# One-hot table layout, place of the bias add, parameter loads, DRAM row order, gather ring and tile count in a two-block macaron transformer kernel

### Which function is being tuned?

```python
x = L0_attn_x                                   # (4, 1024, 128) float32
x = x + 0.5 * ffn0(layernorm(x))                # experts 128 -> 512 -> 128, top 2 of 8, then a layernorm
x = x + attn0(layernorm(x))                     # RoPE
x = x + 0.5 * ffn0(layernorm(x))
x = x + 0.5 * ffn1(layernorm(x))                # top 2 of 8, 1024 places per expert, later tokens dropped
x = x + attn1(layernorm(x))                     # low-rank q, k, v, causal
x = x + 0.5 * ffn1(layernorm(x))

# ffn1: sort the 8192 (token, expert) pairs by expert, gather, two products, scatter back
offsets = arange(N) - starts[bin_ids]
valid = offsets < capacity
xb = zeros((E * capacity + 1, hs)).at[slot].set(xf[src])
h = gelu(einsum('ecf', xb, w1)); y = einsum('ech', h, w2)
out = zeros((T, hs)).at[src].add(flat_w[order][:, None] * yv) + bias

# ffn0: the same sum over all experts, weighted, with exact gelu, b1 and b2, then
_layernorm(out + hidden_states, ln_w, ln_b)
```

### What was edited?

The one-hot tables are laid out as pairs of groups, with the two groups of a pair innermost, instead of 16 groups innermost. `places` and `starts`, which they are compared with, hold 2 copies instead of 16. The scaled bias is added to `x` behind the tile loop, after the last scatter but one, instead of ahead of it. Four loads come first and twelve other parameters are loaded behind the first stage's weights; the fills of attention tiles run at the start of VectorE's program. A partition's 32 tokens lie next to each other in the DRAM tables of tokens and results. The gather ring has eight places and the result ring keeps four. ffn0 runs 39 tiles with loop bodies of eight tiles.

```diff
-TILES = (-(-(2 * T + E * (TS - 1)) // (TS * 4)) * 4, E * CAPACITY // TS)
+TILES = (2 * T // TS + E - 1, E * CAPACITY // TS)
-BODY = (4, 8)
+BODY = (8, 8)
-X_RING = 4
+X_RING = 8
+Y_RING = 4
...
-        places = sb("places", [P, P, HOT], BF16)
-        starts = sb("starts", [P, HALVES, HOT], BF16)
+        places = sb("places", [P, P, 2], BF16)
+        starts = sb("starts", [P, HALVES, 2], BF16)
...
-        hot_place = xnT[:].bitcast(BF16).rearrange("p (h c g) -> p h c g", h=HOT_CHUNKS, g=HOT)
+        hot_place = xnT[:].bitcast(BF16).rearrange("p (h g c u) -> p h g c u", h=HOT_CHUNKS, c=P, u=2)
...
-        both = work[:].rearrange("p (t k d) -> p t k d", t=NT, k=2)
+        both = work[:].rearrange("p (k t d) -> p k t d", k=2, t=NT)
...
-            rows = xd.rearrange("(t p) d -> p t d", p=P)
+            rows = xd.rearrange("(p t) d -> p t d", t=NT)
...
+            if s.k == 0:
+                small = [(lnw[:], ins["lnw"].partition_broadcast(P)),
...
+                for dst, par in small:
+                    sp.dma_start(dst, par).then_inc(par_in, 16)
...
-                    rows = yd[k * T + j * BLK:k * T + (j + 1) * BLK, :].rearrange("(t p) d -> p t d", p=P)
-                    sp.dma_start(both[:, j * TPB:(j + 1) * TPB, k, :], rows).then_inc(gathered[j], 16)
+                    rows = yd[k * T:(k + 1) * T, :].rearrange("(p t) d -> p t d", t=NT)
+                    sp.dma_start(both[:, k, j * TPB:(j + 1) * TPB, :],
+                                 rows[:, j * TPB:(j + 1) * TPB, :]).then_inc(gathered[j], 16)
...
+            first = [(consts[:], ins["consts"]), (rw[0][:], ins["rw0"]), (rw[1][:], ins["rw1"]),
+                     (rb[:], ins["rb"].partition_broadcast(P))]
+            for dst, src in first:
+                act.dma_start(dst, src).then_inc(consts_in, 16)
...
-                moving = hot_tables(s)[1][:, h, :, :, :].rearrange("p a c g -> p (a c) g")
                 for g in range(HOT):
-                    mm = nc.tensor.matmul(ps[:, 5, 0:2 * s.halves], hot_place[:, h, :, g], moving[:, :, g],
+                    mm = nc.tensor.matmul(ps[:, 5, 0:2 * s.halves].rearrange("p (a c) -> p a c", a=2),
+                                          hot_place[:, h, g // 2, :, g % 2],
+                                          hot_tables(s)[1][:, h, :, g // 2, :, g % 2],
                                           start=(h == 0 and g == 0), stop=(h == HOT_CHUNKS - 1 and g == HOT - 1))
...
+            pe.wait_ge(par_in, 16 * N_SMALL)
             for g in range(HB):
                 turn(g)
...
             pe.wait_ge(c_ready, 1)
-            pe.wait_ge(par_in, 16 * N_SMALL)
...
+            v.memset(vall[:, :, :, VW - 1:VW], 1.0)
+            v.memset(vr[:], 0.0)
+            v.memset(ks[64:P, :, :], -1.0)
+            v.memset(qs[64:P, :, :], 0.0)
+            dve.wait_ge(consts_in, 16 * N_FIRST)
...
-                    v.tensor_tensor(one[:, h, :, :], starts[:, 0:w, :], bcast(half[:, g], 1, w),
+                    v.tensor_tensor(one[:, h, :, :, :], bcast(starts[:, 0:w, :], 1, pairs), own(half, w),
                                     ALU.is_equal).then_inc(s.one_ready, 1)
-                    v.tensor_tensor(hot_place[:, h, :, :], places[:], bcast(place[:, g], 1, P), ALU.is_equal)
+                    v.tensor_tensor(hot_place[:, h, :, :, :], bcast(places[:], 1, pairs), own(place, P), ALU.is_equal)
                     dve.wait_ge(s.one_ready, HOT_CHUNKS * s.ffns + h + 1)
-                    v.tensor_tensor(halves[:, h, 0, :, :], one[:, h, :, :], bcast(number[:, g], 1, w),
+                    v.tensor_tensor(halves[:, h, 0, :, :, :], one[:, h, :, :, :], own(number, w),
                                     ALU.mult).then_inc(s.hot_ready, 1)
...
-                dve.wait_ge(s.xn_act, NB * (s.k + 1))
-                v.scalar_tensor_tensor(x[:], bcast((lnb if s.L == 0 else ffn_bias)[:], 1, NT), 0.5, x[:],
-                                       ALU.mult, ALU.add)
...
+                r = (s.tiles - 2) % Y_RING
+                dve.wait_ge(y_out[r], 32 * (s.y0[r] + len(range(r, s.tiles - 1, Y_RING))))
+                dve.wait_ge(s.xn_act, NB * (s.k + 1))
+                link(v.scalar_tensor_tensor(x[:], bcast((lnb if s.L == 0 else ffn_bias)[:], 1, NT), 0.5, x[:],
+                                            ALU.mult, ALU.add))
```

More of the change, by code:

```diff
@@ L178, in __init__, with earlier @@
             before = [int(q[3]) for q in stages[:k] if q.startswith("ffn")]
-            self.ring0 = sum(TILES[q] // X_RING for q in before)
-            self.w0 = [sum(TILES[q] // SHARE[q] // W_SLOTS[q] for q in before if w < W_SLOTS[q])
-                       for w in range(max(W_SLOTS))]
+            def earlier(ring, counts):
+                return [sum(len(range(r, counts[q], ring[q])) for q in before if r < ring[q]) for r in range(max(ring))]
+            self.x0 = earlier((X_RING, X_RING), TILES)
+            self.y0 = earlier((Y_RING, Y_RING), TILES)
+            self.w0 = earlier(W_SLOTS, [n // share for n, share in zip(TILES, SHARE)])
+            self.bodies = -(-self.tiles // self.body)
         else:
@@ L241, in engine_loop, with places_of @@
     return loop
+def places_of(s, i, last):
+    return s.tiles - i * s.body if last else s.body
 def bcast(ap, axis, n):
@@ L295, in build @@
         place, half = sb("place", [P, 2 * NT], BF16), sb("half", [P, 2 * NT], BF16)
-        hot_place = xnT[:].bitcast(BF16).rearrange("p (h c g) -> p h c g", h=HOT_CHUNKS, g=HOT)
+        hot_place = xnT[:].bitcast(BF16).rearrange("p (h g c u) -> p h g c u", h=HOT_CHUNKS, c=P, u=2)
         def hot_tables(s):
             n = s.halves
-            return (work_bf[:, 4 * NT * n:6 * NT * n].rearrange("p (h c g) -> p h c g", c=n, g=HOT),
-                    work_bf[:, 0:4 * NT * n].rearrange("p (h a c g) -> p h a c g", a=2, c=n, g=HOT))
+            return (work_bf[:, 4 * NT * n:6 * NT * n].rearrange("p (h g c u) -> p h g c u", h=HOT_CHUNKS, c=n, u=2),
+                    work_bf[:, 0:4 * NT * n].rearrange("p (h a g c u) -> p h a g c u", h=HOT_CHUNKS, a=2, c=n, u=2))
         lane = lane_t[:, 0:1]
@@ L316, in build @@
         xs = work[:, 3072:3072 + X_RING * 2 * D].rearrange("p (s h d) -> p s h d", s=X_RING, h=2)
-        ys = work[:, 4096:4096 + X_RING * 2 * D].rearrange("p (s h d) -> p s h d", s=X_RING, h=2)
-        both = work[:].rearrange("p (t k d) -> p t k d", t=NT, k=2)
+        ys = work[:, 5120:5120 + Y_RING * 2 * D].rearrange("p (s h d) -> p s h d", s=Y_RING, h=2)
+        both = work[:].rearrange("p (k t d) -> p k t d", k=2, t=NT)
         z = xn
@@ L362, in build @@
         xs_in = [sem(f"xs_in{r}") for r in range(X_RING)]
-        y_out = [sem(f"y_out{r}") for r in range(X_RING)]
+        y_out = [sem(f"y_out{r}") for r in range(Y_RING)]
         gathered = [sem(f"gathered{j}") for j in range(NB)]
@@ L482, in sp_ffn @@
                     weights(w, w)
+            if s.k == 0:
+                small = [(lnw[:], ins["lnw"].partition_broadcast(P)),
+                         (lnb[:], ins["lnb"].partition_broadcast(P)),
+                         (ffn_bias[:], ins["ffn_bias"].partition_broadcast(P)),
+                         (trig[:], ins["trig"]), (wqkv[:], ins["wqkv"]), (bqk[:], ins["bqk"]),
+                         (bv[:], ins["bv"].partition_broadcast(P)), (bo[:], ins["bo"].partition_broadcast(P)),
+                         (wo[0][:], ins["wo0"]), (wo[1][:], ins["wo1"]), (wd[:], ins["wd"]), (wu[:], ins["wu"])]
+                for dst, par in small:
+                    sp.dma_start(dst, par).then_inc(par_in, 16)
+                assert len(small) == N_SMALL
             def body(i, first, last):
-                if last:
-                    return
-                for q in range(s.share - 1, s.body, s.share):
+                for q in range(s.share - 1, places_of(s, i, last), s.share):
                     n, w = i * (s.body // s.share) + q // s.share, (q // s.share) % s.w_slots
+                    if last and n + s.w_slots >= s.tiles // s.share:
+                        return
                     sp.wait_ge(s.y_ready, i * s.body + q + 1)
                     weights(n + s.w_slots, w)
-            bodies(engine_loop(sp), s.tiles // s.body, body)
-            for r in range(X_RING):
-                sp.wait_ge(y_out[r], 32 * (s.ring0 + s.tiles // X_RING))
+            bodies(engine_loop(sp), s.bodies, body)
+            for r in range(Y_RING):
+                sp.wait_ge(y_out[r], 32 * (s.y0[r] + len(range(r, s.tiles, Y_RING))))
             for j in range(NB):
                 for k in range(2):
-                    rows = yd[k * T + j * BLK:k * T + (j + 1) * BLK, :].rearrange("(t p) d -> p t d", p=P)
-                    sp.dma_start(both[:, j * TPB:(j + 1) * TPB, k, :], rows).then_inc(gathered[j], 16)
+                    rows = yd[k * T:(k + 1) * T, :].rearrange("(p t) d -> p t d", t=NT)
+                    sp.dma_start(both[:, k, j * TPB:(j + 1) * TPB, :],
```

(77 more changed lines are left out.)

### What did one profiled run look like?

The page is one execution under the profiler, slowest core; times in us unless marked ns, Lnnn a source line. Parts: engine busy times, 40 slices in busy tenths (PEclk is TensorE's granted clock), DMA queues, the critical chain, the costliest instruction groups (busy, mean ns, idle before and its releaser), DMA issues.

```text
span 2559.6 us, 78465 instructions
## 1 busy us (share of the span) xinstructions
PE 2102.0 (82%) x32780; PEld 1447.7 (57%) x32780; DVE 1532.8 (60%) x2745; ACT 1379.3 (54%) x2884; POOL 760.0 (30%) x895
## 2 busy tenths in 40 slices
PE   3877268999999999994977158849999999995874
PEld 2676223555555555552866147724777777774774
DVE  6200588888888888866000840067777777767103
ACT  3333264777777777773433332244666666674221
POOL 0677331111000000001777137722011101100774
PEclk7899678999999999995999569976999999997997
DMA  4455421011011011002555313233111111111224
GB/s 123 143 170 163 105 72 60 30 33 34 30 33 34 30 34 33 30 12 78 182 162 144 86 52 85 68 102 97 44 46 45 44 44 45 45 31 50 66 83 131
DMA packets 149861, 185.60 MB, mean 73 GB/s; under 512 B 38656, under 2 KB 109216, under 8 KB 149408
## 3 DMA queue, kind: packets, MB, share of 16 engines
q1 hardware_dynamic: 128896, 140.71, 18.1%
q0 software_dynamic: 18432, 37.79, 5.5%
q10 hardware_dynamic: 2208, 2.43, 0.3%
HBM read 133.66 MB, written 41.94 MB: 69 GB/s over the span
## 4 chain that ended last, share of the span: by engine, by line
PE 60%; POOL 15%; DVE 11%; issue 7%; DMA 4%; ACT 2%; SPq 1%; ACTq 0%; POOLq 0%; DVEq 0%
PE ps L867 33%; PE ps L945 14%; POOL results L1020 8%; POOL work L1011 7%; PE ps L763 3%; PE ps L775 3%; PE ps L736 3%; DMA work<-tokens_in,token_of 2%; DVE x L1338 1%; PE ps L888 1%; DVE rowmax L1426 1%; DVE xn L1352 1%; DVE xn L1347 1%; DVE sums L1141 1%; DMA work<-results 1%
## 5 line engine op out<-in xcount | busy, mean ns | idle before, releaser
L656 ACT ACTIVATE work<-ps 128x512 f32<-128x512 f32 (+3 forms) x1792 | 909.3, 553 | 365.6 <-PE ps L867 354.0
L1426 DVE TENSOR_REDUCE rowmax<-ps 128x1 f32<-128x1024 f32 (+7 forms) x1024 | 978.5, 987 | 184.1 <-PE ps L867 171.8
L867 PE MATMUL ps<-qs,ks 128*32 128x512 bf16 (+3 forms) x7168 | 642.7, 357 | 0.1
L867 PE MATMUL ps<-ks,qs 96*32 96x512 bf16 (+3 forms) x7168 | 602.1, 365 | 10.0 <-DVE rowmax L1426 6.3
L945 PE MATMUL ps<-work,vr 128*32 128x256 f32 (+1 forms) x7424 | 601.9, 351 | 1.7 <-ACT osb L644 1.4
L1066 POOL TENSOR_TENSOR mp<-mf,nil 8x128 bf16<-8x128 f32 x128 | 57.2, 447 | 1143.3 <-DVE mf L1434 1143.3
L1011 POOL DMA_INDIRECT work<-tokens_in,token_of x288 | 291.8, 1013 | 349.2 <-DVE token_of L1280 262.7
L867 PEld LDWEIGHTS ps<-qs,ks 128*32 128x32 bf16 x7168 | 257.5, 96 | 121.9 <-ACT work L656 4.9
L867 PE MATMUL ps<-cbf 128*32 128x128 bf16 x4096 | 321.1, 221 | 0.0
L945 PEld LDWEIGHTS ps<-work,vr 128*32 128x32 f32 x7424 | 254.0, 109 | 112.9 <-issue 11.4
L1020 POOL DMA_INDIRECT results<-work,row_of x288 | 284.4, 988 | 90.2 <-issue 83.7
(11 more groups left out here) (182 smaller groups left out, 1587.5 us busy)
## 6 DMA issues: line engine op xcount, KB each, us to landing
wts<-in_experts SPq DMA_DIRECT2D x80, 578.0 KB, 3.8
qs<-q_parts SPq DMA_DIRECT2D x128, 144.0 KB
ks<-k_parts SPq DMA_DIRECT2D x384, 48.0 KB
work<-results SPq DMA_DIRECT2D x64, 256.0 KB, 5.3
tokens_in<-xn SPq DMA_DIRECT2D x8, 1024.0 KB, 5.1
wts<-in_experts SPq DMA_DIRECT2D x16, 512.0 KB, 3.7
q_parts<-parts SPq DMA_DIRECT2D x48, 128.0 KB, 2.4
k_parts<-parts SPq DMA_DIRECT2D x48, 128.0 KB, 2.4
```

Source lines behind the costliest of these rows:

```text
L656: nc.scalar.activation(ws[:, kt, hf * BLK + lo:(hf + 1) * BLK], ps[:, g % 3, lo:BLK], ACT.Exp, scale=s.scale).then_inc(s.exp_done, 1)
L867: mm = nc.tensor.matmul(ps[own, bank, c0:c1], weights[:, own], moving, start=start, stop=stop, skip_group_check=True)
L1426: return v.tensor_reduce(rowmax[:, (r + 2) % RING, q:q + 1], wide, AX.X, ALU.max)
```

### How fast was the old version?

| what | value |
|---|---|
| time, median of 3 runs | 2570.4 us (2569.3 to 2575.73) |
| profiled execution, its own time | 2561.46 us |
| span of the profiled execution | 2559.6 us |
| PE busy | 2102.0 us (82%) |
| DVE busy | 1532.8 us (60%) |
| ACT busy | 1379.3 us (54%) |
| POOL busy | 760.0 us (30%) |
| chain of work that ended last | PE 60%, POOL 15%, DVE 11%, issue 7%, DMA 4%, ACT 2% |

### What happened to the run time?

Run time went down by 2.2%.

| what | before | after |
|---|---|---|
| time, median (range) | 2571.06 us (2569.3 to 2575.73) | 2515.78 us (2513.58 to 2516.26) |
| ratio to before, 95% interval | | 0.9781 (0.9764 to 0.9798) |
| profiled execution, its own time | 2561.46 us | 2513.58 us |
| span of the profiled execution | 2559.6 us | 2511.7 us |

The kernel became 55.3 us faster by the medians; 2517 us had been forecast. The traces are read against the 47.9 us.

A forecast was written before the change was run, and what follows sets the result against it. The ffn tile loops were taken as bound by GpSimd's gathers and scatters. Tile 10, tables 30, start 5, bias 4 and reads 4 us sum to 53 us, so 2517 us, between 2500 and 2543 us 8 times in 10.

The forecast's parts named there:

- the layout: Table matmuls ahead of the loop take about half the time: 9 us less per ffn0 stage, about 6 per ffn1, 30 us.
- The feared loss: VectorE at a third of its speed on two-element rows: some 12 us more a stage, about 2590 us; chance of slower 0.03.
- the missing tile: Tile loop of the two ffn0 stages: one tile fewer saves 5.1 us each, 10 us in all.
- the ring: Tile loops of the ffn stages: eight places for gathered rows let picks run ahead without shortening the loop.
- The step on it: Bias moved behind the loop: gathers no longer held, 3 us four times; most given back at the final issue, 4 us counted.
- The earlier start: Kernel start: the first matmul no longer waits for the last parameter, and routing starts about 5 us earlier.
- longer contiguous reads of the results: Reads of the results behind the loop: about 1 us gained a stage, 4 us.

### Why the forecast came out right, and which of its steps did not

The main cause of the gain is the table layout. The kernel went from 2571.1 to 2515.8 us, and with the old layout put back alone it took 2547.7 us: 31.9 us of the 55.3 us. The forecast gave the layout 30 us, on the ground that TensorE's table products ended long after VectorE had written the tables, and that products with two groups side by side would take half the time. Both held. The windows of the kernel before and of the changed one, over matmuls of the third stage (stretch, length, busy PE, PEld, DVE, ACT, POOL, granted clock, DMA share, GB/s), first the kernel before:
```profile
1179.80:1198.90 19.10, 19.09 (x64) 9.30 (x64) 8.96 (x13) 4.09 (x3) 0.00 (x0) 0.50 0.37 124
```
and the changed one, its first and its last chunk of 16 products:
```profile
1157.90:1160.20 2.30, 2.26 (x16) 1.95 (x16) 2.30 (x3) 1.34 (x1) 0.00 (x0) 0.50 0.00 0
1165.60:1167.00 1.40, 1.34 (x16) 1.13 (x16) 1.18 (x4) 0.00 (x0) 0.00 (x0) 1.00 0.04 12
```
At the same granted clock of 0.50, which is 1.2 GHz, a product takes 298 ns with a step of 32 bytes between the columns it reads (16 bf16 groups innermost) and 141 ns with a step of 4 bytes (two groups innermost). Of this little is due to the table's four columns less: with the old layout put back alone a product of the same width took 291 ns. The Trainium skill's page "SBUF — State Buffer", in the note on cachelines under "Door 1: The DMA port swizzle", says that each access that crosses to a new line of 16 bytes pays a penalty, and that two or more consecutive accesses to one line run at full bandwidth; by that rule every column paid before and none does now. The two product times agree with it. The page gives no size for the penalty. The operand that is loaded ahead of a product changed its step in the same way, and its load only went from 145 to 122 ns (9.30 us for 64, 1.95 us for 16); no run changes one operand alone.

The feared loss, VectorE slower on rows of two elements, did not come: a table operation of 2048 elements takes 1.22 us in both layouts. The term came out at 34.7 us between the traces, a little above 30 us; in the third stage TensorE now ends 1.4 us after the last table, with a granted clock of 1.00, 2.4 GHz, in the last chunk, where half of the old product time would make 2.4 us.

The forecast took the tile loop as bound by GpSimd's issues, four to a tile, so that only the missing tile would shorten it and eight places for gathered rows would not. That was right as far as the pace goes and wrong as to the ring. GpSimd sets the pace at 1.27 us an issue, and one tile fewer in two stages is worth 10 us: with 40 tiles again the two loops were 10.6 us longer (the medians gave 7.2 us). But with four places put back alone the kernel took 2529.4 us, 13.6 us more. The failed inference went from the middle of the loop, where GpSimd never waits, to its start, where it can. With four places 12 gathers, some 15 us, stand ahead of the first scatter, and in the third stage the first result comes 20.3 us after the first gather; GpSimd stood idle for 14.8 us in the four loops. With eight places 20 gathers, about 25 us, stand ahead.

In the kernel before this idle time was only 3.1 us, and that misled. There the first result of the third stage came 18.0 us after the first gather, and 12 issues with one of them held for 3 us filled that time. The faster tables took away a cover: the weights of the ffn0 stages are fetched when the tables are written, and in the third stage that was 11.3 us before the first gather and is now 0.75 us before it. First the kernel before, whose first gather starts at 1201.12:
```profile
1189.84 3.69 SPq L463 DMA_DIRECT2D wts<-in_experts  x4
```
and the changed kernel, whose first gather starts at 1168.97:
```profile
1168.22 3.71 SPq L474 DMA_DIRECT2D wts<-in_experts  x4
```
The windows of the first gathers, first the kernel before:
```profile
1201.00:1209.00 8.00, 0.66 (x2) 0.29 (x2) 5.36 (x6) 0.12 (x1) 6.97 (x4) 0.50 0.09 25
```
and the changed kernel:
```profile
1171.00:1177.00 6.00, 0.28 (x2) 0.29 (x2) 0.00 (x0) 0.00 (x0) 4.48 (x6) 0.52 0.93 320
```
The DMA share is 0.93 where it was 0.09, and TensorE starts on the first tile 5.5 us after the second gather's issue ended, where it took 1.6 us before. In the ffn1 stages, whose weights are fetched earlier, four places cost only 1.6 and 0.7 us of idle. The kernel with the old table layout alone, which fetches the weights 10.3 us ahead again, bears this out: TensorE's first work on gathered rows comes 4.0 us after the first gather, where the changed kernel has 7.74 us. No run moved the weights by themselves, so that they are the cause of the delay stays an inference.

The bias is one VectorE operation of 4.4 us, which moved from ahead of the tile loop to its end. The step on it was right in its mechanism and too hopeful in size. The forecast counted 4 us of gain: 12 us for the gathers no longer held, most of it given back where the bias would hold the last scatter. All of it was given back, and more. The last scatters took 5.0 us instead of 1.0 us, and the reads of the results start 16.2 us later after them in sum. With the bias put back ahead of the loop the kernel took 2514.5 us, 1.3 us less, so the move gained nothing. That the vector operation does this, and no other wait, is shown by a kernel whose bias waits for the last scatter: its last scatters take 0.97 us and it runs in 2501.9 us, 13.9 us less than the changed kernel. The hold can be read closely: in the kernel before, the changed one and those with one or two edits undone, 28 issues start while the bias operation runs, and each ends 0.82 to 0.85 us after it, whenever it started. The Trainium skill's "GPSIMD Engine Reference", section 1, lists GpSimd's SBUF interfaces as shared with VectorE, with contention against VectorE operations that have two SBUF inputs. The bias operation has two, and the traces agree: an issue that starts beside it takes 3.0 to 5.0 us, and one without it 0.97 us. The loop's own VectorE operations, which read at most one tensor from SBUF and take 0.42 us, leave the issues at 0.94 to 1.00 us. No run has an operation as long as the bias with one such input, so that the second input is the reason is not shown by itself.

The earlier start, with only four loads ahead of the first stage, was estimated at 5 us and came to 6.75 us up to the first table operation: TensorE's first matmul moved from 18.09 to 9.66 us. This was read from the traces and not tried by itself.

The forecast's 4 us for longer contiguous reads of the results did not come. From the read's issue to VectorE's first use of it the stages take 3.72, 3.73, 3.71 and 3.78 us against 3.63, 3.92, 3.73 and 3.64 us before; no run put the old row order back. Behind that VectorE's own work sets the pace, and the rest of the kernel is 3.7 us longer by the traces, mostly around the attention stages; what makes these 3.7 us stays open. It may be scatter between executions: the changed kernel with four places and with 40 tiles, which share this part, differ in it by 4.1 us.

So the sum of 53 us fitted partly by luck, since its errors cancelled. By the traces, whose spans differ by 47.9 us, tables and start gave 6.4 us more than counted. The loops gave 26.4 us: 10.6 us for the tile, 12.5 us for the gathers no longer held and 3.3 us that is about GpSimd's idle time of before, while the eight places, worth 15.6 us of loop time in the changed kernel, mostly made up for the cover that the faster tables took away. The last scatters took back 16.2 us, the reads gave nothing, and the rest cost 3.7 us.

### What carries over to other kernels?

Choose the innermost dimension of a table for the engine that waits for it: here VectorE kept its speed with two elements innermost, and TensorE's time for a product halved. A pace that is set by one engine's issues says nothing of the loop's start; count the issues that stand ahead of the first one that depends on a result, against the time in which that result comes, and count again when something ahead of the loop gets faster. A long VectorE operation on two SBUF tensors is best put where GpSimd has nothing left to issue, here behind the last scatter (2501.9 us) and not 0.3 us ahead of it (2515.8 us).

### What did the runs show of the hardware that was not expected?

TensorE's granted clock stayed at 0.50 through 19.1 us of table products without a gap in the third stage of the kernel before, and at 0.50 again through 18.6 us of them with the old layout put back alone. In the changed kernel, with 7.8 us of products and gaps of 0.3 to 0.7 us between chunks, it was 0.50 in the first chunk of that stage and 1.00 in the fourth, some 8 us after the first product began. In the ffn1 stages of the changed kernel it was 1.00 in the third chunk and back at 0.50 to 0.61 in the fourth. So a stretch in which the profile shows TensorE busy throughout can stay at the lower clock.

An indirect gather or scatter took GpSimd 0.94 to 1.00 us, with 0.30 us between two; the first gather of a loop took 1.0 to 1.1 us. One that started while a VectorE operation of 4.4 us on two SBUF tensors ran ended 0.82 to 0.85 us after that operation: it took 3.0 to 4.4 us as a gather and 5.0 us as a last scatter, even where the operation had started only 0.24 us earlier. A gather that had started 0.15 to 0.5 us ahead of the operation was not held.
